# First attention of a vision tower: maxima in one queue over all blocks, their parts written by additions, their rows copied by ScalarE

### What is the reference?

```python
def _L0_attn_ref(x, Wq, bq, Wk, bk, Wv, bv, beta):
    Q = jnp.einsum('bsd,ed->bse', x, Wq) + bq          # x: (2, 4096, 64), after a layer norm
    K = jnp.einsum('bsd,ed->bse', x, Wk) + bk
    V = jnp.einsum('bsd,ed->bse', x, Wv) + bv
    attn = jnp.einsum('bse,bte->bst', Q, K) / sqrt_d
    ...
    for n, T in enumerate((24.0, 720.0)):
        bias = bias + beta[n] * jnp.cos(two_pi * absdiff / T)
    scores = jax.nn.softmax(attn + bias[None, :, :], axis=-1)
    return jnp.einsum('bst,bte->bse', scores, V)
```

### Which lines change?

The list of steps takes the maxima of all later blocks from one queue: two of them stand ahead of block 0, and each pair of units takes one before its "exp" steps and one behind them, in pair 7 too, where they belong to block g + 2. The three parts of the maxima are written by an addition of a tile of zeros (two inputs) where they were written by a copy. The two copies of the turned rows move from VectorE to ScalarE. A memset of the zero tile on GpSimd is new, and VectorE waits for it before the first step.

```diff
-    steps += rest + [("close", 0), ("turn", 0)]
+    ahead = iter([("max", g, i) for g in range(1, B * NQ) for i in range(MAX_STEPS)])
+    steps += rest + [("close", 0), ("turn", 0), next(ahead), next(ahead)]
     for g in range(B * NQ):
-        ahead = iter(range(MAX_STEPS if g + 1 < B * NQ else 0))
         for p in range(PAIRS):
-            i = next(ahead, None)
-            if i is not None:
-                steps.append(("max", g + 1, i))
+            steps += itertools.islice(ahead, 1)
             steps += [("exp", g, 2 * p), ("exp", g, 2 * p + 1)]
-            for i in itertools.islice(ahead, 2 if p in (1, 3) else 1):
-                steps.append(("max", g + 1, i))
+            steps += itertools.islice(ahead, 1)
...
-        nm = sb("nm", [P, 3, SUB])
+        nm, zero = sb("nm", [P, 3, SUB]), sb("zero", [P, SUB])
...
             def _(act):
...
+                    elif step[0] == "turn":
+                        g = step[1]
+                        j = g % NQ
+                        act.wait_ge(nm_turned, g + 1)
+                        act.wait_ge(q_rows_in, 16 * 2 * len(QUERY_PARTS))
+                        for a in range(2):
+                            rows = slice(a * C + MAX_ROW, a * C + MAX_ROW + 3)
+                            act.activation(QB_rows[rows, j * QB:(j + 1) * QB], turned[rows, 0:QB], ACT.Copy).then_inc(nm_rows, 1)
...
             def _(pool):
...
+                pool.memset(zero[:, :], 0.0).then_inc(nm_zero, 1)
...
             def _(dve):
...
-                dve.wait_ge(nm_zero, 2)
+                dve.wait_ge(nm_zero, 3)
...
-                            part = dve.tensor_copy(nm_p[:, :, row], nm[:, i, :].unsqueeze(2).broadcast_to([P, SUB, 2]))
+                            part = dve.tensor_tensor(nm_p[:, :, row], nm[:, i, :].unsqueeze(2).broadcast_to([P, SUB, 2]),
+                                                     zero[:, :].unsqueeze(2).broadcast_to([P, SUB, 2]), ALU.add)
...
-                    elif step[0] == "turn":
-                        g = step[1]
-                        j = g % NQ
-                        dve.wait_ge(nm_turned, g + 1)
-                        for a in range(2):
-                            rows = slice(a * C + MAX_ROW, a * C + MAX_ROW + 3)
-                            dve.tensor_copy(QB_rows[rows, j * QB:(j + 1) * QB], turned[rows, 0:QB]).then_inc(nm_rows, 1)
```

### Where does the old version spend its time?

How to read it: one execution, slowest core, us unless ns; L and a number is a source line. 1 busy time by engine, 2 the same in 40 slices (tenths; PEclk the granted TensorE clock), 3 DMA queues, 4 the chain that set the end, 5 groups by cost and what they waited for, 6 DMA issues and landing times. The chain is left out here.

```text
span 2877.8 us, 36460 instructions
## 1 busy us (share of the span) xinstructions
PE 2493.7 (87%) x14102; PEld 954.9 (33%) x14102; DVE 1842.1 (64%) x3015; ACT 1281.2 (45%) x1488; POOL 970.0 (34%) x748
## 2 busy tenths in 40 slices
PE   7027999999999978999795899999999998869998
PEld 0013333333333323333264443333233332233332
DVE  1966555555555536666665668999888884048887
ACT  3022333333333335555333566666666666733332
POOL 1934777767777760000034981000000000110000
PEclk9998999999999988999896899999999999969999
DMA  7000000000000010000000000000000000010000
GB/s 123 6 17 1 1 1 1 1 1 1 1 1 1 1 29 1 1 1 1 11 1 9 2 1 1 1 1 1 1 1 1 1 1 2 1 31 4 8 8 12
DMA packets 36879, 20.67 MB, mean 7 GB/s; under 512 B 31796, under 2 KB 35640, under 8 KB 36255
## 3 DMA queue, kind: packets, MB, share of 16 engines
q1 hardware_dynamic: 36708, 18.36, 3.3%
HBM read 15.65 MB, written 2.49 MB: 6 GB/s over the span
## 5 line engine op out<-in xcount | busy, mean ns | idle before, releaser
L1159 DVE TENSOR_REDUCE at_mx<-at_max_ps 128x1 f32<-128x512 f32 (+3 forms) x1152 | 669.9, 639 | 142.7 <-PE at_max_ps L1011 89.6
L1088 ACT ACTIVATE at_probs<-at_exp_ps 128x1024 f32<-128x1024 f32 (+3 forms) x576 | 523.8, 951 | 267.9 <-PE at_exp_ps L1033 208.1
L610 POOL TENSOR_TENSOR at_total<-at_total,at_probs 128x1024 f32<-128x1024 f32 x224 | 528.4, 2359 | 182.8 <-ACT at_probs L571 163.5
L657 DVE CUSTOM_DVE_ANT_0 at_with_bias<-at_max_ps,at_spread 128x1024 bf16<-128x1024 f32 x256 | 313.2, 1224 | 312.5 <-PE at_max_ps L488 312.1
L571 ACT ACTIVATE at_probs<-at_exp_ps 128x1024 f32<-128x1024 f32 x256 | 262.2, 1024 | 518.2 <-PE at_exp_ps L517 511.1
L1011 PE MATMUL at_max_ps<-at_KT,at_QT 96*128 96x512 bf16 (+3 forms) x1152 | 369.7, 370 | 5.6 <-DVE at_mx L1159 4.9
L1033 PE MATMUL at_exp_ps<-at_QT,at_KT 99*128 99x512 bf16 (+3 forms) x1152 | 332.4, 366 | 8.5 <-ACT at_probs L1088 5.0
L1423 PE MATMUL moe_up<-XT,moe_w 64*128 64x512 f32 x1280 | 333.5, 636 | 2.3 <-DVE moe_hidden L1559 1.9
L1566 DVE TENSOR_TENSOR moe_hidden<-moe_hidden,moe_gate_ps 128x1024 f32<-128x1024 f32 (+1 forms) x152 | 253.3, 1666 | 112.1 <-ACT moe_hidden L1504 101.6
L1048 PE MATMUL at_o_ps<-at_probs,at_V 128*32 128x512 f32 (+3 forms) x2304 | 290.4, 576 | 11.9 <-ACT at_probs L1088 11.8
L1131 POOL TENSOR_TENSOR at_heads<-at_heads,at_rec 128x1024 f32<-128x1024 f32 x16 | 30.4, 1901 | 744.9 <-DVE at_rec L1177 744.7
(11 more groups left out here) (272 smaller groups left out, 2912.3 us busy)
## 6 DMA issues: line engine op xcount, KB each, us to landing
x_rows<-x_rows_dram SPq DMA_DIRECT2D x8, 504.0 KB
x_chan<-x_chan_dram SPq DMA_DIRECT2D x2, 1024.0 KB, 9.8
x_rows<-x_rows_dram SPq DMA_DIRECT2D x4, 512.0 KB
out_dram<-U SPq DMA_DIRECT2D x16, 128.0 KB, 1.8
moe_w<-moe_w_dram SPq DMA_DIRECT2D x3, 576.0 KB
moe_w<-moe_w_dram SPq DMA_DIRECT2D x2, 704.0 KB
at_QT<-at_nm_turned SPq DMA_DIRECT2D x48, 4.0 KB
tap_weights_tok<-wd_scratch SPq DMA_DIRECT2D x4, 144.0 KB, 3.1
```

Of the source, the lines that this page charges most:

```text
L610: pool.tensor_tensor(block_sum, block_sum, probs[:, n % PROBS, :, :], ALU.add).then_inc(total_step, 1)
L657: dve.tensor_tensor_reduce(with_bias[:, :], max_ps[:, :, :].rearrange("p a q -> p (a q)"), spread[:, start:start + 1024], 1.0, LOWEST, ALU ...
L1088: act.activation(probs[:, units % PROBS, :, c0:QB], exp_ps[slot % 2][:, :, c0:QB], ACT.Exp, scale=HD ** -0.5).then_inc(slot_done, 1)
L1159: dve.tensor_reduce(mx[:, n % 2, h * SUB + s, c:c + 1], max_ps[maxes % MAX_BUFS][:, 0:keys], AX.X, ALU.max).then_inc(max_read, 1)
```

### What were the times without the change?

| | |
|---|---|
| time, median of 3 runs | 2874.15 us (2873.45 to 2877.22) |
| the profiled execution | 2879.59 us, its span 2877.8 us |
| busy over the span | PE 87%, DVE 64%, ACT 45%, POOL 34%, PEld 33% |
| granted TensorE clock, mean of the span | 0.958 |
| L657, bias and maximum on VectorE | 256 times, mean 1224 ns |
| L571, exponential on ScalarE | 256 times, mean 1024 ns |
| L610, running sum on GpSimd | 224 times, mean 2359 ns |

### What did the forecast say?

TensorE was taken to bound the first attention, with 3.68 us idle per block to win; 2.67 + 0.80 + 0.4 - 0.35 = 3.5 us in fifteen blocks, 53 us, less about 3 once, gave 2822 us, range 2813 to 2835.

### What happened to the run time?

Change in run time: -1.1%.

| | before | after |
|---|---|---|
| time, median | 2875.68 us (2873.45 to 2880.05, 4 runs) | 2845.97 us (2841.05 to 2846.35, 4 runs) |
| profiled execution, its span | 2879.59, 2877.8 us | 2845.74, 2843.9 us |
| busy: PE, DVE, ACT, POOL | 87%, 64%, 45%, 34% | 88%, 63%, 46%, 34% |
| granted TensorE clock, mean | 0.958 | 0.957 |

The ratio is 0.9891, its 95% interval 0.9874 to 0.9908: 29.7 us less. The forecast was 2822 us.

The account below looks back on a forecast made before the run.

Parts of the forecast that it names:

- spreading the maxima over all eight pairs: First attention's query blocks: removes TensorE's two waits of 1.33 us for VectorE to read the shared PSUM tile, 2.67 us per block.
- additions in place of slow copies, and so no wait at the block's end: Block's end: additions replace copies of 1.59 us each and the parts get over a microsecond more, so 0.80 us per block goes.
- fewer refills: First attention's blocks: fewer stops mean fewer refills of TensorE, estimated at 0.4 us less per block.
- the other stages don't change: Everything outside the first attention was to keep its time, adding nothing to the 50 to 53 us gain.
- The rows on ScalarE: Row copies moved from VectorE to ScalarE stand on the path: about 0.35 us more wait per block.
- The queue's start: Three maxima queued ahead of the first exponential serialise once against VectorE, giving about 3 us back.
- The feared loss of clock: TensorE without pauses granted 0.90 in place of 1.00: sixteen blocks cost 83 us against 52 won, 2905 us; slower: chance 0.02.

Follow-up runs that it names:

- the one with the old order: Kernel after with the old order of the maxima (three in pairs 1 and 3, none in pair 7), additions and rows on ScalarE kept: 2876.62 us, ratio 1.0012.

### Why the forecast named the right cause and gave too large a gain

**Main cause of the measured outcome.** The gain of 29.7 us comes from spreading the maxima over all eight pairs of a block. With that change alone, parts still written by copies and rows still copied by VectorE, the kernel took 2844.7 us, 29.2 less than before and within 1.3 us of the whole change (2846.0). In the first attention TensorE sets the pace (46.4 of 50.1 us busy per block). A block is worked through in eight pairs of units of keys. In the pairs that held three maxima, two stood side by side on one PSUM tile, and TensorE waited 1.33 us for VectorE to read it, twice per block. Those waits are gone, as is one of 0.80 us ahead of the transposes; a block fell from 50.2 to 47.7 us. This part of the forecast was right.

**The step that failed: additions in place of slow copies, and so no wait at the block's end.** The forecast saw that the copies of the maxima's parts took 1.59 us each in the mean for eight elements, and took that for a property of the copy, which an addition would not have. It isn't. With additions in the new kernel the three parts took 0.25, 2.26 and 0.19 us (0.90 in the mean), with copies in the same order 0.92 us in the mean. The long addition ended 0.04 us after one of GpSimd's running additions of 2.4 us, and all 110 parts of over 2.2 us, in the five traces that have such parts, ended 0.04 to 0.05 us after one. With only the tile of the negative maximum and its remainders moved from SBUF to PSUM, so that each addition and subtraction reads SBUF once and not twice, each part took 0.19 us while GpSimd was busy throughout, and the kernel took 2827.1 us instead of 2846.0. So the length was a wait for GpSimd. The trace before showed it already: the same copies took 0.18 us each ahead of block 0, where GpSimd was idle, and the mean of 1.59 us over three parts of 0.25, 2.27 and 2.27 us hid that the time was all or nothing. The question to ask was what else ran and ended with the long ones.

The Trainium skill, in "SBUF — State Buffer", section "Who interferes with whom", states that "A DVE instruction with two SBUF inputs contends with a GpSimd instruction that reads SBUF", and that copies can contend as well through a mode that uses both ports. The traces agree that both kinds wait: 2.26 us for the addition and 2.27 us for the copy beside GpSimd, 0.2 us for both where it pauses. In which mode the copy ran no trace here shows. By the same section an instruction with at most one SBUF input outside those modes stays clear of GpSimd, and the run with the tile in PSUM agrees, with 0.19 us.

**What it cost.** The last of a block's eight pairs, which had no maximum before, now has two, and VectorE's reading of the first stands behind the parts in its queue. So where the forecast had no wait left, the 0.80 us ahead of the transposes went and 1.15 us ahead of the pair's second maximum came. With this term the forecast's sum per block comes out as measured: 2.67 + 0.80, plus 0.34 by which TensorE's busy time fell (46.42 to 46.08 us; the forecast had estimated 0.4 for fewer refills), less 0.32 for the rows and 1.15 for the new wait, is 2.34 us, and a block fell from 50.10 to 47.77 us; the forecast had 3.5. By the two kernels that differ only in the place of the tile, the wait costs 47.66 - 46.37 = 1.29 us per block, and 20 us at the end of the attention (1019.7 against 999.8 us). That is most of the distance of 24 us between the forecast (2822) and the result. Without this wait the attention ends 54 us earlier than before (54.4), where the forecast had said 50 to 53.

**A second term, put at nothing: "the other stages don't change".** The first expert layer, whose code is the same in all kernels, took longer. Stretches that start 45 us behind the end of the attention and end 0.6 to 0.7 us ahead of ScalarE's last copy of the layer's result, in the kernel before, the kernel after, and the one with the tile in PSUM (length; busy us of TensorE, its weight loads, VectorE, ScalarE and GpSimd; granted clock):

```profile
1099.79:1416.99 317.20, 307.37 (x1460) 105.09 (x1460) 191.54 (x284) 165.44 (x165) 0.00 (x0) 0.99 0.00 1
```

```profile
1065.30:1385.60 320.30, 310.47 (x1476) 108.05 (x1476) 191.60 (x284) 165.41 (x165) 0.00 (x0) 0.98 0.00 1
```

```profile
1045.38:1370.08 324.70, 314.85 (x1476) 111.15 (x1475) 191.58 (x284) 165.41 (x164) 0.00 (x0) 0.97 0.00 1
```

These took 317.2, 320.3 and 324.7 us at granted clocks of 0.99, 0.98 and 0.97; with the order of the maxima alone it was 317.0. Counted from ScalarE's last copy of the attention to its last copy of the layer, which takes in the same 1560 matmuls each time, it was 363.5, 366.5 and 370.9 us, with TensorE busy for 326.1, 329.1 and 333.5: the extra time is TensorE's, at the lower clock. So 3 us of the attention's gain were lost there in the kernel after, and 7.5 with the tile in PSUM.

**The rows on ScalarE** were judged rightly: they stand on the path, two copies take 1.20 us where VectorE's took 0.88, and TensorE's wait for them grew from 0.22 to 0.54 us, 0.32 where the forecast had 0.35. With the rows back on VectorE a block took 47.36 us in place of 47.66.

**The queue's start** was to cost about 3 us once, because three maxima stand ahead of the first exponential. The waits came, 1.34 and 1.33 us ahead of the second and the third. No run prices the start alone. From its transposes to the next, block 0 took 52.5 us (260.8 to 313.3) where it took 51.7 before, but that kernel lost 3.27 us ahead of the transposes there, to three long copies, and the new block 0 holds two maxima more, which later blocks are spared. The granted clock rose later, too; the same five microseconds before and after, columns as above:

```profile
265.00:270.00 5.00, 3.66 (x26) 1.44 (x26) 1.98 (x3) 2.05 (x2) 2.35 (x1) 0.98 0.00 0
```

```profile
265.00:270.00 5.00, 3.67 (x16) 1.14 (x14) 2.46 (x4) 0.00 (x0) 0.00 (x0) 0.50 0.00 0
```

**The feared loss of clock** inside the attention's later blocks did not come: the granted clock is 1.00 from 400 to 880 us, in the run with the fewest pauses too.

**What stays open.** The profiled execution of the kernel after ends the attention 34.5 us earlier than that of before and the medians differ by 29.7; with the tile in PSUM it is 54.4 and 46.8. The expert layer accounts for 3 and 7.5 us of that. Part of the rest is that the profiled execution of before took 2879.6 us, above the medians of 2875.7 and 2873.9 of that kernel. Why the lower clock lasts longer in the expert layer is not shown. It isn't scatter alone: from the attention's last copy to the layer's, the kernel before, the one with the order alone and the one with the old order took 363.3 to 363.5 us, the kernel after and the one with the rows back on VectorE 366.5, and the one with the tile in PSUM 370.9. It doesn't follow the attention's gain alone either, since the order alone gained as much as the whole change and lost nothing here.

### What carries over to other kernels?

When a tiny instruction of VectorE shows a mean far above its work, look at its single durations and at what GpSimd ran: if the long ones end with GpSimd's instruction, another operation with two SBUF inputs waits just the same, and the operation with one input moved to PSUM doesn't. Before work is put into a stretch that gave something else time to finish, write down what then queues behind that something: here the reading of a maximum came to stand behind the wait. Spreading the users of a single PSUM tile evenly, so that none stand side by side, was worth 1.33 us of TensorE's time per pair of neighbours.

### What did the runs show of the hardware?

- A VectorE addition of eight elements per partition takes 0.19 us alone and up to 2.37 us behind a running GpSimd addition of 2.4 us; a copy of the same size takes 0.18 and up to 2.36 us. It is a matter of phase: with the rows on VectorE two of three parts were hit in block 0, one in each of the next thirteen, and two again in the last that prepares a next one; in the kernel before all three were hit in block 0 and two in each of the others.
- A single wait of 3.6 us of TensorE was followed by 5 us at a granted clock of 0.53 (the lower level, 1.2 GHz, is 0.5), though TensorE was busy through all of them; it had been fully busy at 1.00 for the 10 us before. In the kernel before, the wait of 3.27 us at the end of block 0 was followed by a granted clock of 0.86 from 315 to 320 us, with TensorE busy throughout. Waits of 1.15 to 1.33 us in the blocks left the clock at 1.00.
